# Two transformer layers on eight cores: expert up products started from the LN2 output with composed W_o·W_1, experts in plain f32, head reordered, half of x issued on ScalarE's queue

**Profile.** How to read it: one execution, slowest core, us unless ns; L and a number is a source line. 1 busy time by engine, 2 the same in 40 slices (tenths; PEclk the granted TensorE clock), 3 DMA queues, 4 the chain that set the end, 5 groups by cost and what they waited for, 6 DMA issues and landing times.

```text
span 117.6 us, 1800 instructions; the slowest of 8 cores (111.6 to 117.6 us)
## 1 busy us (share of the span) xinstructions
PE 94.2 (80%) x444; PEld 73.3 (62%) x444; DVE 54.3 (46%) x134; ACT 39.6 (34%) x87; POOL 36.6 (31%) x49
## 2 busy tenths in 40 slices
PE   4479549569799979999969793789746999999950
PEld 2065338257577847888858581456314999999940
DVE  0000794341689982025843049962615053165652
ACT  3104660000171321292605451246802052357400
POOL 4000009950099700016604204747490000000030
PEclk9999995555799999999999999999995556999997
DMA  0999999710009680000000000000000000000002
GB/s 9 202 162 302 423 329 306 275 71 0 8 3 366 188 334 0 3 0 8 0 0 0 0 0 0 3 0 6 0 0 0 0 0 0 0 0 6 6 0 89
DMA packets 2129, 9.11 MB, mean 77 GB/s; under 512 B 253, under 2 KB 663, under 8 KB 1431
## 3 DMA queue, kind: packets, MB, share of 16 engines
q1 hardware_dynamic: 1911, 8.42, 21.4%
q10 hardware_dynamic: 208, 0.58, 2.8%
HBM read 8.74 MB, written 0.26 MB: 76 GB/s over the span
## 4 chain that ended last, share of the span: by engine, by line
PE 52%; DVE 17%; issue 10%; DMA 8%; ACT 5%; POOL 3%; DVEq 1%; POOLq 1%; SPq 0%; ACTq 0%
PE U L1051 8%; DMA x<-d_x 8%; PE D L922 6%; PE D L800 6%; DVE stage L609 5%; PE M L880 5%; PE T L827 5%; PE U L911 4%; PE M L911 2%; DVE late L667 2%; PE M L840 2%; PE M L970 2%; PE T L880 1%; PE D L893 1%; PE D L866 1%
## 5 line engine op out<-in xcount | busy, mean ns | idle before, releaser
L407 POOL TENSOR_TENSOR rstd<-mv,mhalf 128x2 f32<-128x2 f32 (+1 forms) x9 | 6.3, 702 | 41.9 <-DVE mv L641 41.9
L922 PE MATMUL D<-dn_w,r 128*128 128x256 f32 x64 | 16.3, 382 | 0.5 <-DVE dn_w L624 0.5
L922 PEld LDWEIGHTS D<-dn_w,r 128*128 128x128 f32 x64 | 11.8, 190 | 2.3 <-issue 0.9
L911 PE MATMUL U<-x1T,up_w 128*128 128x256 f32 x44 | 11.5, 387 | 0.9 <-DVE x1T L583 0.7
L399 POOL TENSOR_TENSOR mup_lo<-stage,mup_hi 128x512 fp32r<-128x512 f32 x5 | 6.4, 1282 | 12.5 <-ACT mup_hi L472 12.5
L827 PE MATMUL T<-cols,x 128*128 128x128 f32 x28 | 5.7, 321 | 5.2 <-DVE x L647 2.6
L911 PEld LDWEIGHTS U<-x1T,up_w 128*128 128x128 f32 x44 | 8.0, 190 | 2.6 <-issue 1.4
L489 ACT ACTIVATE r<-U,cols 128x256 f32<-128x256 f32 x11 | 5.2, 472 | 10.8 <-PE U L911 10.8
L609 DVE SCALAR_TENSOR_TENSOR stage<-stage 128x512 f32<-128x512 int32 x8 | 8.5, 1067 | 0.0
L827 PEld LDWEIGHTS T<-cols,x 128*128 128x128 f32 x28 | 3.8, 162 | 7.5 <-issue 7.0
L547 ACT ACTIVATE r<-U,cols 128x256 f32<-128x256 f32 x10 | 4.7, 474 | 9.8 <-PE U L1051 9.8
(11 more groups left out here) (165 smaller groups left out, 202.3 us busy)
## 6 DMA issues: line engine op xcount, KB each, us to landing
stage<-d_q SPq DMA_DIRECT2D x3, 1024.0 KB, 15.4
stage<-d_moe_up SPq DMA_DIRECT2D x1, 1280.0 KB, 6.2
stage<-d_moe_dn SPq DMA_DIRECT2D x1, 1280.0 KB, 6.8
stage<-d_q SPq DMA_DIRECT2D x2, 512.0 KB, 10.5
l<-d_l SPq DMA_DIRECT2D x1, 520.0 KB, 19.5
x<-d_x SPq DMA_DIRECT2D x2, 256.0 KB, 7.2
late<-d_lora ACTq DMA_DIRECT2D x1, 480.0 KB, 8.8
rows<-d_rows SPq DMA_DIRECT2D x1, 256.0 KB, 18.9
```

The lines of the kernel that those rows point to most:

```text
L407: g.tensor_tensor(rstd[n][:, at], mv[n][:, at, 1], mhalf[:, 0:at.stop - at.start], ALU.pow).then_inc(ln_r[n], 1)
L911: op = mm(u_bank(n), up_w[:, t, k * P:(k + 1) * P], x1T[:, t, half(h)], start=t == 0, stop=t == DT - 1, skip_group_check=True)
L922: return mm(presum(2, 2 * h + c), rbuf[n % RING][:, tok(c)], dn_w[:, k, :], start=k == 0 and (c == 0 or h == 1), stop=k == HT - 1, skip_gr ...
```

**Starting point.**

| | us |
|---|---|
| median of 2 runs | 121.36 (119.66 to 123.05) |
| the profiled execution, its own time | 119.26 |
| span of its slowest core (core 5) | 117.6 |
| spans of the 8 cores | 111.6 to 117.6 |
| busy TensorE, VectorE, ScalarE, GpSimd | 94.2, 54.3, 39.6, 36.6 |
| mean granted TensorE clock, core 5 | 0.892 |

**Computes.**

```python
x = _layernorm(x + _L0_attn_ref(x))        # channel attention: softmax(x^T x), 256x256
x = _layernorm(x + _L0_ffn_ref(x, ...))    # 4-bit weights with LoRA, 256 -> 1024 -> 256, relu
x = _layernorm(x + _L1_attn_ref(x, ...))   # shift mix, LN, k and v, scan over time, W_output
x = _layernorm(x + _L1_ffn_ref(x, ...))    # shared expert + top-2 of 8 experts, 256 -> 128 -> 256
# inside _L1_attn_ref
x_shift = einsum('btd,ed->bte', roll(x, -T // 2), W_shift) * g + x * (1 - g)
x_norm = layernorm(x_shift) * ln_gamma + ln_beta
wkv = exp(-u * sigmoid(x_norm @ W_key.T)) * (x_norm @ W_value.T)
state = state * w + wkv_t                  # scan over 512 steps, 64 states
output = einsum('bts,ds->btd', states, W_output)
# inside _L1_ffn_ref
logits = xf @ gate_w; gates = softmax of the top 2, zero elsewhere
h = gelu(einsum('nd,edh->neh', xf, w1) + b1)
routed = einsum('ne,ned->nd', gates, einsum('neh,ehd->ned', h, w2) + b2)
shared = gelu(xf @ shared_w1 + shared_b1) @ shared_w2 + shared_b2
```

**Modification.** The expert up product of x3 = LN(x2n + W_o s) is taken apart: before its per-token scale it is x2n times W_1 plus s times the composed matrix (W_o centred over its columns, times W_1). The composed matrices and the composed gate weights are made on the chip inside the FFN (wo_turn, compose). The x2n parts (h) run in the layer 1 chain, where warm steps were; the states' parts (hS) follow the scan. VectorE applies the per-token 1/std (hmul) to the sums, and the gate logits are likewise made of x2n and the states. The experts use f32 operands, with no splitting of weights or hidden tiles. The expert weights have tiles of their own and are loaded without a wait. In the head, warm steps are longer and more, the order of turns and LoRA steps is another, and GpSimd makes part of the LoRA stacks. The second half of x and then the LoRA factors go ahead of cols on ScalarE's queue.

```diff
 PLAN = {
     "pe": """
-    warm.0.6 energy.0 energy.1 energy.2 energy.3 xT.0 xT.1 xT.2 xT.3 PT.0 PT.1 lora.0 lora.1 attn.0 attn.1 lora.2 lora.3 attn.2 attn.3
-    x1T.0 x1T.1 up.0 up.1 lora.4 up.2 down.0 up.3 down.1 lora.5 up.4 down.2 up.5 down.3 x1T.2 lora.6 up.6 down.4 lora.7 up.7 down.5 x1T.3
-    down.6 up.8 up.9 down.7 up.10 up.11 centre down.8 up.12 y2T.0 y2T.1 down.9 up.13 shift.1 shift.0 down.10 up.14
-    down.11 y3T.1 y3T.0 up.15 down.12 kv.0 rbc.0 down.13 down_last.0 down_last.1
-    y2T.2 y2T.3 warm.1.2 shift.3 shift.2 y3T.3 y3T.2 warm.2.4 kv.1 rbc.1 warm.2.4 resid.4.0 resid.4.1 warm.2.6
-    outp.0 outp.1 warm.2.7 x3T.0 x3T.1 warm.2.3 logits.0 eup_high.0 logits.1 eup.0 eup.1
-    resid.5.0 resid.5.1 eup.2 eup.3 edown.0 gT edown.1 eup.4 gbc.0 gbc.1 eup.5 gbc.2 gbc.3 gbias eup.6 eup.7 edown.2 eup.8 eup.9
-    edown.3 edown.4 edown.5 edown.6 edown.7 edown_last.0 edown_last.1
+    warm.18 energy.0 energy.1 energy.2 energy.3 xT.0 xT.1 xT.2 xT.3 warm.6 PT.0 PT.1 warm.2 attn.0 attn.1 lora.0 lora.1 attn.2 attn.3
+    lora.2 lora.3 x1T.0 x1T.1 up.0 up.1 up.2 lora.4 up.3 down.0 down.1 lora.5 up.4 up.5 down.2 down.3 x1T.2 lora.6 up.6 wo_turn up.7
+    down.4 lora.7 down.5 x1T.3 compose.0 down.6 compose.1 down.7
+    up.8 up.9 centre y2T.0 y2T.1 down.8 up.10 shift.1 shift.0 down.9 up.11 down.10 up.12 y3T.1 y3T.0 down.11 x2T.1 kv.0 up.13 down.12 rbc.0
+    up.14 down.13 up.15 down_last.0 down_last.1
+    h.0.0 y2T.2 y2T.3 h.0.1 shift.3 shift.2 h.0.2 y3T.3 y3T.2 h.0.3 kv.1 x2T.3 h.0.4 rbc.1 h.1.0 resid.4.0 resid.4.1 h.1.1
+    outp.0 outp.1 logits hS.0.2.1.3 h.1.2 h.1.3 h.1.4 rbc4 hS.4.6.5.7 hS.8.9 gT resid.5.0 resid.5.1 gbc.0 gbias edown.0 edown.1 gbc.1 edown.2 edown.3
+    gbc.2 edown.4 edown.5 gbc.3 edown.6 edown.7 edown_last.0 edown_last.1
     """,
     "act": """
-    lora_hi.0 softmax.0 softmax.1 xT.0 soft_scale.0 soft_scale.1 xT.2 PT.0 lora_hi.1 x1T.0 up.0 up.1 gate_consts up.2
-    up.3 up.4 up.5 x1T.2 up.6 up.7 x1T.3 up.8 up.9 b2_high moe.0.0 up.10 up.11 moe.0.1 y2T.0 up.12 moe.1.0 up.13 keep_scale.0
-    up.14 moe.1.1 y3T.1 y3T.0 up.15 moe.2.0 kv_copy.0 kv_tanh.0 kv_exp.0 gate_hi moe.2.1
-    y2T.2 y2T.3 keep_scale.2 y3T.3 y3T.2 moe.3.0 kv_copy.1 kv_tanh.1 kv_exp.1 gelu_table moe.3.1 moe.4.0 moe.4.1
-    x3T.0 x3T.1 eup.0 eup.1 gating eparts.0 eparts.1 eup.2 eup.3 gT eup.4 eparts.2 eup.5 eparts.3 eup.6 eparts.4 eup.7 eparts.5 eup.8
-    eparts.6 eup.9 eparts.7 eparts.8 eparts.9
+    softmax.0 softmax.1 soft_scale.0 soft_scale.1 xT.2 xT.3 PT.0 lora_hi x1T.0 up.0 up.1 up.2 gate_consts
+    up.3 up.4 up.5 x1T.2 up.6 wo_mean up.7 wo_turn x1T.3 compose.0 compose.1 b2_high up.8 up.9 y2T.0 up.10 up.11 keep_scale.0
+    y3T.1 y3T.0 up.12 x2T.1 up.13 kv_copy.0 up.14 kv_tanh.0 kv_exp.0 up.15
+    y2T.2 y2T.3 keep_scale.2 y3T.3 y3T.2 kv_copy.1 x2T.3 kv_tanh.1 kv_exp.1 gelu_table
+    states_up gating rbc4 x3.0 x3.1 gelu.0 gelu.1 gT gelu.2 gelu.3 gelu.4 gelu.5 gelu.6 gelu.7 gelu.8 gelu.9
     """,
     "dve": """
-    softmax.0 softmax.1 deq.0 soft_recip.0 soft_recip.1 xT.1 soft_scale.0 soft_scale.1 xT.3 lora_stack.0 deq.1 PT.1 add.0
-    ln_sum.1.0 ln_sum.1.1 ln_aggr.1.0 ln_aggr.1.1 ln_apply.1.0 ln_apply.1.1 add.1 x1T.1
+    softmax.0 softmax.1 xT.0 soft_recip.0 soft_recip.1 soft_scale.0 soft_scale.1 xT.1 PT.1 deq.0 deq.1
+    ln_sum.1.0 ln_sum.1.1 ln_aggr.1.0 ln_aggr.1.1 add.0 ln_apply.1.0 ln_apply.1.1 add.1 x1T.1
     ln_sum.1.2 ln_sum.1.3 ln_aggr.1.2 ln_aggr.1.3 deq.2 add.2 ln_apply.1.2 ln_apply.1.3 deq.3 add.3 deq.4 add.4
     deq.5 add.5 deq.6 add.6 deq.7 add.7 y2.0 y2.1 centre ln_sum.2.0 ln_sum.2.1 ln_aggr.2.0 ln_aggr.2.1 y2T.1
-    kv_consts keep.0 keep.1 keep_scale.1 y3.1 y3.0 ln_sum.3.1 ln_sum.3.0 ln_aggr.3.1 ln_aggr.3.0 kvn.0 x2_own.1 wkv.0 scan.0
+    kv_consts keep.0 keep.1 keep_scale.1 y3.1 y3.0 ln_sum.3.1 ln_sum.3.0 ln_aggr.3.1 ln_aggr.3.0 kvn.0 wkv.0 scan.0
     y2.2 y2.3 ln_sum.2.2 ln_sum.2.3 ln_aggr.2.2 ln_aggr.2.3 keep.3 keep.2 keep_scale.3 y3.3 y3.2
-    ln_sum.3.3 ln_sum.3.2 ln_aggr.3.3 ln_aggr.3.2 x2_own.3 kvn.1 wkv.1 scan.1
-    ln_sum.4.0 ln_sum.4.1 ln_aggr.4.0 ln_aggr.4.1 ln_apply.4.0 ln_apply.4.1 x3T.0 x3T.1 gating gates eparts.0 gates_write eparts.1
-    egate.2 egate.3 eparts.2 egate.4 eparts.3 egate.5 eparts.4 egate.6 eparts.5 egate.7 eparts.6 egate.8 eparts.7 egate.9 eparts.8 eparts.9
-    ln_sum.5.0 ln_aggr.5.0 ln_sum.5.1 ln_aggr.5.1 ln_apply.5.0 ln_apply.5.1
+    ln_sum.3.3 ln_sum.3.2 ln_aggr.3.3 ln_aggr.3.2 kvn.1 wkv.1 scan.1
+    ln_sum.4.0 ln_sum.4.1 ln_aggr.4.0 ln_aggr.4.1 gating gate_scale hmul.0 gates gates_write hmul.1 hmul.2 egate.0 hmul.3 egate.1 hmul.4
+    egate.2 egate.3 ln_sum.5.0 ln_aggr.5.0 ln_sum.5.1 ln_aggr.5.1 ln_apply.5.0 ln_apply.5.1
     """,
     "pool": """
-    consts lora_stack.1 ln_rstd.1.0 ln_rstd.1.1 with_bias.0 with_bias.1 gate_consts l1_fold with_bias.2 with_bias.3
-    moe.0.0 moe.0.1 ln_rstd.2.0 moe.1.0 ln_rstd.3.0 moe.1.1 gate_lo moe.2.0 ln_rstd.2.1 moe.2.1 ln_rstd.3.1 b2_split moe.3.0 moe.3.1
-    moe.4.0 moe.4.1 ln_rstd.4.0 ln_rstd.5.0 ln_rstd.5.1
+    consts stack_up stack_more ln_rstd.1.0 stack_dn ln_rstd.1.1 stack_last with_bias.0 with_bias.1 gate_consts with_bias.2 with_bias.3 l1_fold wo_centre
+    b2_split ln_rstd.2.0 x2n.1 ln_rstd.3.0 ln_rstd.2.1 x2n.3 ln_rstd.3.1 ln_rstd.4.0 ln_rstd.5.0 ln_rstd.5.1
     """,
 }
 
 
 
 ORDER = {engine: steps(text) for engine, text in PLAN.items()}
-TURNS = ("xT", "PT", "x1T", "y2T", "y3T", "x3T")
-BANK_TURNS = [[s for s in ORDER["pe"] if s[0] in TURNS and s[0] != "PT" and s[1] % 2 == i] for i in range(2)]
+TURNS = ("xT", "PT", "x1T", "y2T", "y3T", "x2T")
+OFF_BANK = [("PT", 0), ("PT", 1), ("xT", 2), ("xT", 3)]
+BANK_TURNS = [[s for s in ORDER["pe"] if s[0] in TURNS and s not in OFF_BANK and s[1] % 2 == i] for i in range(2)]
...
-        gbc_banks = Tb + [Mb[1], Mb[0]]
+        h_banks = Ub + Db + Tb[:1]
+        gbc_banks = [Mb[1]] + Ub + Db[:1]
...
-        mup = stage[:, 0:NU * D].rearrange("p (u t h) -> p u t h", u=NU, t=DT)
-        mdn = stage[:, NU * D:2 * NU * D].rearrange("p (u d) -> p u d", u=NU)
-        mup_hl, mdn_hl = pair("mup", [P, NU, DT, P]), pair("mdn", [P, NU, D])
+        mup, mdn = sb("mup", [P, NU, DT, P]), sb("mdn", [P, NU, D])
...
-            for i in range(NS // 2):
-                sp.dma_start(x[:, 2 * i:2 * i + 2, :], d_x[:, 2 * i:2 * i + 2, :]).then_inc(ld_x[i], 16)
+            sp.dma_start(x[:, 0:2, :], d_x[:, 0:2, :]).then_inc(ld_x[0], 16)
...
-            sp.wait_ge(added, 3)
-            sp.dma_start(mup.rearrange("p u t h -> p (u t h)"), d_mup).then_inc(ld_mup, 16)
-
-            sp.wait_ge(added, 5)
-            sp.dma_start(mdn.rearrange("p u d -> p (u d)"), d_mdn).then_inc(ld_mdn, 16)
+            sp.dma_start(mup[:].rearrange("p u t h -> p (u t h)"), d_mup).then_inc(ld_mup, 16)
+            sp.dma_start(mdn[:].rearrange("p u d -> p (u d)"), d_mdn).then_inc(ld_mdn, 16)
...
+            def wo_centre():
+
+                pool.wait_ge(wo_summed, 1)
+                g.tensor_scalar(woc[:], l1[0:S, W_WO:W_GW], wo_mean[:], None, ALU.subtract).then_inc(wo_done, 1)
+
+            def x2n_step(s):
+
+                pool.wait_ge(ln_r[2], s // 2 + 1)
+                pool.wait_ge(y2_out[s], 1)
+                g.tensor_scalar(x2n[:, s // 2, :], x2[:, s, :], mv[2][:, s, 0:1], rstd[2][:, s:s + 1],
+                                ALU.subtract, ALU.mult).then_inc(x2n_out, 1)
...
-            def moe_low(p, m):
-                hl, raw = ((mup_hl, mup), (mdn_hl, mdn))[m]
-
-                pool.wait_ge(lora_ps, 8)
-
-                pool.wait_ge(moe_hi, 2 * p + m + 1)
-                at = (slice(None), slice(2 * p, 2 * p + 2))
-                g.tensor_tensor(hl[1][at], raw[at], f32(hl[0][at]), ALU.subtract).then_inc(moe_lo, 1)
...
+            act.dma_start(x[:, 2:4, :], d_x[:, 2:4, :]).then_inc(ld_x[1], 16)
+            act.dma_start(lora, d_lora).then_inc(ld_lora, 16)
             act.dma_start(cols[:], d_cols).then_inc(ld_cols, 16)
-            act.dma_start(lora, d_lora).then_inc(ld_lora, 16)
...
+            def compose(i):
+
+                act.wait_ge(comp_ps, i + 1)
+                if i == 0:
+                    a.activation(wc[:, 0:4 * P], Mb[1][:], ACT.Copy).then_inc(comp_sb, 1)
+                else:
+                    a.activation(wc[0:S, 4 * P:6 * P + E], Mb[1][0:S, 0:2 * P + E], ACT.Copy).then_inc(comp_sb, 1)
+
+            def states_up():
+
+                act.wait_ge(scan_done, 2)
+                a.activation(states_hi[S:2 * S, :], states[0:S, HALF:T], ACT.Copy).then_inc(st_up, 1)
+
+            def rbc4():
+
+                act.wait_ge(rbc4_ps, 1)
+                a.activation(r4_row[:], Tb[1][:, 0:HALF], ACT.Copy).then_inc(r4_sb, 1)
+
+            def x3_step(o):
+
+                act.wait_ge(ln_r[4], 1)
+                a.activation(x3[:, o, :], presum(4, o), ACT.Copy, scale=rstd[4][:, o:o + 1]).then_inc(ln[4], 1)
...
-            def moe_high(p, m):
-                hl, raw = ((mup_hl, mup), (mdn_hl, mdn))[m]
-
```

(272 more changed lines are left out.)

146 lines of the change are left out of this document (61 added, 85 removed).

**Estimate beforehand.** It took the tail as a chain into TensorE work and TensorE as nearly saturated in the FFN: 119.3 minus 7 minus 4.5 plus 4.8 plus 1, about 113.5, perhaps 1 less through VectorE; predicted 112.5 us, 107.5 to 117.5.

**After the run.** Slower: a run takes 11.3% more time than it did.

| | before | after |
|---|---|---|
| median us | 119.53 (10 runs, 117.06 to 125.52) | 131.29 (11 runs, 130.75 to 131.77) |
| ratio | | 1.1127, 95% interval 1.1067 to 1.1187 |
| span of the slowest core in the profile | 117.6 | 129.7 |
| busy TensorE, slowest core | 94.2 | 117.1 |
| busy VectorE, ScalarE, GpSimd, slowest core | 54.3, 39.6, 36.6 | 46.0, 32.4, 31.1 |

The account below looks back on a forecast made before the run.

Parts of the forecast that it names:

- The head's warm steps: Head, 20 to 28 us at clock 0.50: added warm steps may lift it, worth 2 to 3 us of 4 to 5.
- an x that arrives sooner: Head: x arrives at 10.5 us, and two queues may bring it 2 us sooner.
- a slower outcome: Head clock stays low, later cols delays softmax and turns, tail gain shrinks to 1 us: about 123 us; slower 0.06.
- The tail: Behind the scan: about 28.5 us shrinks to 19.7 of TensorE work plus about 2 of waits, giving back 7 us.
- The FFN stage: FFN, TensorE nearly saturated: 20 composing products, 2 turns and the turns of x2n add about 22 times 0.22, 4.8 us.
- The layer 1 chain: Layer 1 chain: the h products inside it may delay its short steps by 1 us.

**Why the prediction was wrong.**

**The main cause: the new head brings TensorE's clock down to 0.81 of full for the rest of the kernel.** The change adds zero products in the head (18 instead of 6 ahead of the channel energy, 8 more behind it), and issues the second half of x, and the LoRA factors, ahead of cols on ScalarE's queue. On the slowest core TensorE then works from 1.47 to 11.5 us without a gap, the clock falls from 1.00 to 0.81 between 12 and 13 us, and it never comes back to 1.00. In one execution the cores that kept their clock (0.94 to 0.95) took 114 to 116 us and those at 0.78 to 0.80 took 128 to 130. With this head load alone put into the kernel before, that kernel took 127.4 us instead of 117.9. With the head load alone taken out of the changed kernel, it took 118.2 us, beside 118.2 for the kernel before. That is 5.7 us above the forecast of 112.5: without the clock's fall the change would have brought nothing, and the terms of the later stages, below, say why.

**The head's warm steps: the step that failed.** The prediction read a stretch at a clock of 0.50 in the head and counted 2 to 3 us of gain for zero products that lift it, 2 us for an x that arrives sooner; its sum had no cost for either. On a core that keeps its clock the zero products did what was hoped. Windows of core 0, the kernel before (busy us of TensorE, weight loads, VectorE, ScalarE and GpSimd with their counts; granted clock; DMA share; GB/s):

```profile
16.00:20.00 4.00, 4.00 (x12) 3.12 (x11) 1.62 (x4) 0.00 (x0) 4.00 (x3) 0.50 0.96 328
20.00:24.00 4.00, 1.68 (x6) 0.93 (x4) 1.16 (x4) 0.00 (x0) 3.46 (x3) 0.50 0.47 176
```

and the same windows of core 0 after the change:

```profile
16.00:20.00 4.00, 4.00 (x20) 3.11 (x19) 3.31 (x7) 0.65 (x1) 3.85 (x3) 1.00 0.96 325
20.00:24.00 4.00, 1.01 (x7) 0.62 (x6) 1.59 (x3) 0.00 (x0) 3.03 (x4) 1.00 1.05 367
```

The first up product of layer 0 starts at 25.25 us instead of 29.35, 4.1 earlier, within the 4 to 5 that were forecast. But x gave little of it: the turns of x wait for cols, start at 12.11 us instead of 10.78 and end at 13.2 instead of 13.4, so nearly all of the 4.1 comes behind them. That the sum of the two terms came out is in part luck. What the prediction lacked is that a third level exists beside 1.00 and 0.50, that cores can fall to it under this head, and that it costs every later stage. It named a slower outcome, but through a head that stays at 0.50; the clock fell with more work in the head, not with less.

A rule of the Trainium skill bears on this: "TensorE: Matmul & The Clock Gate", Part 1, tells of a peak-current limiter that takes a whole die to 13/16 of 2.4 GHz once three of its cores run dense matmuls, and holds it there while the load lasts. The level agrees (13/16 is 0.8125, the rows show 0.81), and so does the holding (0.81 in every window of 8 us from 60 to 100 us on the slowest core). The extent does not: cores 0 and 1 of die 0 ran at 0.95 and 0.94, and cores 2 and 3 at 0.80 and 0.78, in one execution.

The same section of the Trainium skill says that all-zero operands don't trip this limiter. The runs fit that: 18 zero products alone in the kernel before left it at 118.5 us, with 6 of 96 spans at the lower clock. No run shows that the level seen here is this limiter.

**Which part of the head does it is only half settled.** With 18 zero products and its loads left as they were, the kernel before kept its time (6 of 96 spans of a core at the lower clock). With the new loads and 6 zero products ahead of the energy, the changed kernel took 118.0 us (8 of 80). Both are near what the kernel before showed beside them (10 of 152). With the whole head load every execution of either kernel fell. But the changed kernel with its zero products kept and only the second half of x back on SyncE's queue fell too, in 4 of 5 executions (16 of 40 spans), where the kernel before with 18 zero products fell in 2 of 12. It still had the 8 later zero products, the LoRA factors ahead of cols, and its own order of steps behind them; which of these does it was not tried.

In the profile of the kernel before with the whole head load, all eight cores begin the energy between 6.6 and 8.1 us and do its 16 records in 3.62 us without a gap; with the zero products alone five of eight had a gap of 0.35 to 0.58 us in it. That the fall comes from all cores doing dense f32 products of real data at once and at full clock is thus my reading, argued from the timelines. It is not shown: no run shifted the cores against each other, and the same pace on all eight cores did not always bring the fall. Four cores in the profile of the changed kernel kept their clock under it, and so did all eight in one execution with x back on SyncE's queue (117.0 us).

**The tail: the term was mis-sized.** Forecast were 7 us, from 28.5 us between scan and last expert product down to 21.5. The 28.5 was read on the slowest core, where about 8 us ran at 0.56. On core 0, which kept its clock, it was 24.6 before (82.09 to 106.66 us) and is 23.9 after (85.88 to 109.78): 0.7 us. The lines of core 0 that bound it, the scan and the last down products, before and then after:

```profile
81.08 1.01 DVE L725 TENSOR_TENSOR_SCAN states<-decay,states,prob 64x384 f32<-64x384 f32 x1 [0.17 <-DVE prob L710]
102.33 4.33 PE D L800 x36
```

```profile
84.87 1.01 DVE L726 TENSOR_TENSOR_SCAN states<-decay,states,prob 64x384 f32<-64x384 f32 x1 [0.17 <-DVE prob L711]
108.90 0.88 PE T L1107 x4
```

So about 4 of the 7 us were the clock of one slow stretch on one core, which the rewrite does not save, and the new tail is 2.4 us longer than the 21.5 that were counted. The f32 down products cost the 0.43 us each that was counted, and the ten state products 3.1 us instead of 4.3. But the logits took 1.6 us instead of 0.5, the gate rows and bias 1.9 instead of 1.2, the first down product behind each of four gate rows 0.2 more, and the window from 90 to 94 us, which does the h products that are left, ran at a clock of 0.63.

**The FFN stage: 8.6 us longer, not 4.8.** On core 0 the stretch from the first up product to the last down product of layer 0 went from 39.75 us (29.35 to 69.10) to 48.33 (25.25 to 73.58). Its bounds, before and then after:

```profile
29.35 1.97 PE L911 MATMUL U<-x1T,up_w 128*128 128x256 f32 x8 [0.68 <-DVE x1T L583]
66.35 2.75 PE L922 MATMUL D<-dn_w,r 128*128 128x256 f32 x12
```

```profile
25.25 3.36 PE U L901 x8
72.05 1.53 PE D L912 x6
```

Its chain of waits after the change, in part:

```profile
39.93 0.93 POOL woc L375
40.86 0.35 issue
41.21 0.31 PE M L996 x2
41.51 1.76 PE U L901 x4
43.27 1.71 PE D L912 x4
...
46.78 1.95 PE M L1010 x32
...
49.79 1.02 PE M L1010 x8
50.81 0.18 PE M L1014 x4
```

The composed products take 3.15 us (1.95, 1.02 and 0.18), with turns 3.7, less than the 4.8 that were counted, as one of them takes 0.12 us (1.95 for 16) and not 0.22. But TensorE waits 2.7 us for the centred W_o, which ScalarE and GpSimd make late in their orders, and behind that idle time the clock is at half: an up step and a down step take 1.76 and 1.71 us instead of 0.86 each, 1.8 us more. The stretch at the lower clock at the stage's start adds 1.4: the first eight records take 3.36 us instead of 1.97, in a window at 0.58 (24 to 28 us), behind 2.99 us in which TensorE waits for GpSimd's LoRA stacks. So the zero products moved the slow stretch out of the head, and a shorter one came back at the head of the FFN. None of these waits was in the prediction. They were read from the trace and not tried by themselves.

**The layer 1 chain: no price.** Forecast was 1 us more for the h products (the x2n parts of the expert up products) placed in it; from the last down product to the end of the scan it took 13.0 us before and 12.3 after on core 0, so they fit into the waits.

**The sum without the clock's fall.** On core 0: 4.1 off in the head, 8.6 on in the FFN, 0.7 off in the layer 1 chain, 0.7 off in the tail, together 3.1 on; the last expert product indeed ends 3.1 us later (109.78 instead of 106.66). The changed kernel came out level with the kernel before when 12 of its zero products were taken out (ratio 0.9949, interval 0.9881 to 1.0016) and when the whole head load was (118.2 us beside 118.2). The 3.1 us of core 0 need not show in the time, which is that of the slowest core: core 0 was the quickest before, at 111.6 us; the slowest took 117.6 at a clock of 0.892. With the head load undone the slowest of the eight took 116.7 at 0.922.

**What to carry to other kernels.**

Zero products that keep TensorE's clock up can cost more than they give when eight cores run: look at the granted clock of every core, not of one, before and after adding them, and undo the added load by itself when a kernel gets slower on some cores only. Here a clock of 0.50 followed idle time (a wait of 2.7 us in the FFN) and one of 0.81 followed more work in the head, so the cure for one can bring the other. Take the length of a stage from a core that kept its clock, or the clock's loss is counted as work that a rewrite will save.
